# Moving the read of a pair's shift and two value projections in a fused attention kernel

### Which function is being tuned?

```python
x = x + proj(attention(qkv(group_norm(x))))   # x: (16, 192, 32, 32), float32
# group_norm: 32 groups of 6 channels over the 1024 positions
qkv = einsum('bnc,oc->bno', xt, qkv_w)         # 6 heads of 32, N = 1024 tokens
attn = softmax(einsum('bhnd,bhmd->bhnm', q, k) * 32 ** -0.5, axis=-1)
out = einsum('bhnm,bhmd->bhnd', attn, v)
out = einsum('bnc,oc->bno', out, proj_w) + proj_b
```

### What was edited?

VectorE reads a shift in the slot of its transpose, ahead of the fourth row maximum (unit 3), where it read it at the start of the next slot. SP moves the divided heads of the second and third pair one slot later (6 and 14 in place of 5 and 13), behind the transfer of the shift, which stays in slots 6 and 14. The value projections at slots 11 and 14 go to 9 and 11, so slot 9 gets a fill and slot 14 has none.

```diff
-V_SLOTS = (7, 8, 11, 14)
+V_SLOTS = (7, 8, 9, 11)
...
-MOVED = (23, 21, 21)
+MOVED = (23, 22, 22)
...
+SHIFT_UNIT = 3
...
             def step(st):
                 for s in range(SLOTS):
                     for u in range(SCORE_UNITS):
-                        if u == 0 and s > 0 and st.extra(s - 1) is not None:
+                        if u == 0 and s > 0 and st.extra(s - 1) is not None and st.extra(s - 1)[0] != "shift":
                             read(st, s - 1)
+                        if u == SHIFT_UNIT and st.extra(s) is not None and st.extra(s)[0] == "shift":
+                            read(st, s)
```

### What did one profiled run look like?

The page is one execution under the profiler, slowest core; times in us unless marked ns, Lnnn a source line. Parts: engine busy times, 40 slices in busy tenths (PEclk is TensorE's granted clock), DMA queues, the critical chain, the costliest instruction groups (busy, mean ns, idle before and its releaser), DMA issues.

```text
span 1516.4 us, 51069 instructions
## 1 busy us (share of the span) xinstructions
PE 1418.9 (94%) x22044; PEld 633.5 (42%) x22044; DVE 1160.5 (77%) x2008; ACT 1193.5 (79%) x1999; POOL 1314.8 (87%) x639
## 2 busy tenths in 40 slices
PE   3799999999999999999999999999999999999986
PEld 1234444444444444444444444444444444443321
DVE  4788878778787877878887788788778877877822
ACT  2278887978888797888978788797978879777774
POOL 4168998989999898998989899898989989888993
PEclk9799999999999999999999999999999999999998
DMA  3323151513515152251514226161432414142202
GB/s 107 65 48 82 38 114 45 108 37 86 94 58 114 45 102 43 82 98 58 114 45 96 49 66 114 58 107 32 100 65 66 86 45 93 28 98 43 65 23 84
DMA packets 88729, 110.02 MB, mean 73 GB/s; under 512 B 38968, under 2 KB 51384, under 8 KB 88504
## 3 DMA queue, kind: packets, MB, share of 16 engines
q1 hardware_dynamic: 88504, 106.76, 31.5%
HBM read 42.71 MB, written 13.14 MB: 37 GB/s over the span
## 4 chain that ended last, share of the span: by engine, by line
PE 53%; POOL 15%; DMA 10%; SPq 8%; ACT 8%; DVE 3%; issue 2%; DVEq 0%; POOLq 0%; ACTq 0%
PE max_ps L536 13%; PE scores_ps L536 13%; PE heads_ps L656 12%; PE extra_ps L536 8%; POOL prob_pairs L866 7%; PE extra_ps L614 6%; POOL prob_pairs L872 5%; DMA sums_spread<-sums_sb 5%; SPq L428 4%; ACT probs L799 4%; DMA inv_sb<-inv_rows 2%; SPq L494 2%; DVE half_max L965 1%; POOL heads_lo L856 1%; DMA q_stack<-shift_rows 1%
## 5 line engine op out<-in xcount | busy, mean ns | idle before, releaser
L965 DVE TENSOR_REDUCE half_max<-max_ps 128x1 f32<-128x512 f32 x1536 | 984.6, 684 | 237.0 <-PE max_ps L536 222.0
L799 ACT ACTIVATE probs<-scores_ps,exp_scale 128x512 f32<-128x512 f32 x1536 | 969.1, 696 | 193.0 <-PE scores_ps L536 181.8
L866 POOL TENSOR_TENSOR prob_pairs<-probs 128x1024 f32<-128x1024 f32 x380 | 893.0, 2375 | 111.3 <-ACT probs L799 110.7
L536 PE MATMUL scores_ps<-q_stack,k_stack 98*32 98x512 f16 x6144 | 618.1, 382 | 22.2 <-ACT probs L799 14.1
L536 PE MATMUL max_ps<-k_stack,q_stack 96*32 96x512 f16 x6144 | 622.8, 385 | 10.2 <-DVE half_max L965 5.0
L656 PE MATMUL heads_ps<-probs,v_sb 128*32 128x512 f32 x3072 | 405.1, 595 | 2.5 <-ACT probs L799 1.0
L536 PEld LDWEIGHTS max_ps<-k_stack,q_stack 96*32 96x32 f16 x6144 | 180.0, 97 | 228.3 <-DVE half_max L965 80.7
L536 PEld LDWEIGHTS scores_ps<-q_stack,k_stack 98*32 98x32 f16 x6144 | 181.4, 97 | 218.0 <-ACT probs L799 77.0
L872 POOL TENSOR_TENSOR prob_pairs<-prob_pairs 128x1024 f32<-128x1024 f32 x96 | 226.2, 2379 | 0.0
L614 PE MATMUL extra_ps<-prob_pairs,ones 128*32 128x512 f32 x1128 | 139.6, 592 | 0.0
L656 PEld LDWEIGHTS heads_ps<-probs,v_sb 128*32 128x32 f32 x3072 | 100.7, 111 | 70.6 <-issue 15.1
(11 more groups left out here) (139 smaller groups left out, 937.3 us busy)
## 6 DMA issues: line engine op xcount, KB each, us to landing
q_stack<-qk_hi SPq DMA_DIRECT2D x96, 128.0 KB, 4.0
k_stack<-qk_hi SPq DMA_DIRECT2D x96, 128.0 KB, 5.1
inv_sb<-inv_rows SPq DMA_DIRECT2D x47, 256.0 KB
x_sb<-x SPq DMA_DIRECT2D x16, 512.0 KB, 6.6
x_sb<-x SPq DMA_DIRECT2D x32, 256.0 KB, 8.0
x_res<-x SPq DMA_DIRECT2D x16, 512.0 KB, 3.8
out<-x_res SPq DMA_DIRECT2D x15, 512.0 KB, 3.3
q_stack<-qk_lo SPq DMA_DIRECT2D x48, 128.0 KB, 4.0
```

The lines of the kernel that those rows point to most:

```text
L536: last = pe.matmul(to[at:at + D, :], weights[:, at:at + D], moving, start=start, stop=stop)
L799: nc.scalar.activation(probs[:, a, s % RING, HALF * half:HALF * (half + 1)], scores_ps[:, u_bank(s, u), :], ACT.Exp, scale=exp_scale[:, 0: ...
L866: nc.gpsimd.tensor_tensor(prob_pairs[:, a, q, :], probs[:, a, (s - 1) % RING, :], probs[:, a, s % RING, :], ALU.add).then_inc(pairs_added, 1)
L965: nc.vector.tensor_reduce(half_max[:, a, tile, half:half + 1], max_ps[:, bank, :], AX_X, ALU.max).then_inc(max_read[bank], 1)
```

### What were the times without the change?

| what | before |
|---|---|
| median of 3 runs | 1518.55 us |
| profiled execution | 1518.21 us |
| its span | 1516.4 us |
| TensorE matmuls busy | 1418.9 us (94%) |
| VectorE busy | 1160.5 us (77%) |
| ScalarE busy | 1193.5 us (79%) |
| GpSimd busy | 1314.8 us (87%) |
| granted TensorE clock, mean | 0.987 |

### What was predicted before the run?

TensorE was taken to set the end, its matmuls filling 94% of the span. Terms of 17 + 7 + 5 = 29 us, a third back as waits for exps, left about 20 us gained: 1498 us, range 1483 to 1513 us.

### Faster or slower?

Faster: a run takes 1.6% less time than it did.

| what | before | after |
|---|---|---|
| median | 1517.59 us (4 runs) | 1494.13 us (4 runs, 1492.6 to 1497.24) |
| ratio to before | | 0.9844, interval 0.9811 to 0.9877 |
| span of the profiled execution | 1516.4 us | 1490.8 us |

What follows compares the result with a forecast made beforehand.

Steps and rivals of the forecast that it cites:

- The bank held by the late read: Slot 14: VectorE reads the shift only after waiting for sums_spread, holding the shared PSUM bank; reading earlier gains 17 us.
- The shift's transfer behind the heads: Pair's scores: SP issued four moves of heads before the shift's transfer; sending the shift first gains 7 us.
- The value projection in slot 9's idle time: Slot 9: the moved projection lands where matmuls waited 0.42 us for ScalarE's exps; 6 us over fifteen steps, counted as 5.
- the emptied slot 14 as a second reason why the bank wait would go: Slot 14: besides the earlier read, nothing fills the bank there after the change; part of the 17 us term.
- A third given back as waits for exps: TensorE, no longer waiting for the bank, waits more for exps: a third of 29 us lost, about 20 us gained.
- the third term: Slot 9: the value projection moved there fills time in which matmuls waited for exps, counted as 5 us.
- the forecast of 20 us gained: Whole kernel: terms of 17, 7 and 5 us sum to 29 us, less a third returned as waits for exps.
- The way to be slower: Slots 9 to 12: late exps and GpSimd pair sums lose 1 us net in fifteen steps, 1534 us; over 1% slower 0.05.

### Why the forecast of 1498 us held, and which of its steps did not

**The main cause.** The shift of the third pair went from its transpose (slot 13) to the scores that use it (slot 16) past two unrelated waits. VectorE read it behind its wait for the softmax sums' transfer, which held the shared bank and so TensorE's slot 14. SP issued it behind the divided heads, for which it waited on GpSimd, and this held the scores at the end of slot 15. Each of the two gives a little under half of the gain, and both together all of it: with the early read alone the kernel took 1509.3 us (ratio 0.9925), with the heads moved later alone 1510.0 us (0.9928), with both and the value projections left where they were 1494.0 us (0.9826), which is the time of the full change (1494.1 us, 0.9844) within the intervals. In the kernel before SP issued the shift 6.0 to 7.1 us after the transpose in twelve of fifteen steps; in the changed one it issued it 1.9 us after in all. In the five of fifteen steps of the kernel before in which VectorE did not read it late (2.02 us after the transpose), slot 14 took 3.43 to 3.44 us; in the other ten, with the read 2.8 to 5.2 us after, it took 4.1 to 8.0 us.

**The bank held by the late read, taken as 17 us.** This held. On top of the heads moved later, the early read took the ratio from 0.9928 to 0.9826, 1.0% of 1521 us or about 15.5 us. To price it from the 13.6 us of matmul waits plus their hidden tails, and not from the 43.3 us of weight-load waits, was sound. Alone, the early read was worth about 11 us, with 7 to 16 us in its interval: slot 14 fell by 0.85 us and slot 15 grew by 0.37 us, because an earlier TensorE met the late transfer of the shift.

**The shift's transfer behind the heads, taken as 7 us.** The mechanism was right and the size probably too small. With the heads moved later alone the kernel took 1510.0 us against 1520.8 us, a ratio of 0.9928 or 11 us, with 7 to 15 us in its interval. By slots, in one trace, it is 0.49 us in slot 15, 0.09 in slot 7 and 0.08 in slot 14 of each of fifteen steps, some 10 us.

**The value projection in slot 9's idle time, counted as 5 us.** This step failed. Slot 9 does take in a projection for only 0.13 us. But the time it left behind was not free to take: slot 14 without it waits for VectorE, which had six row maxima to do back to back (3.61 us in one step), so it takes 3.691 us empty and 3.835 us with the projection, on average. With the other two parts in place the value slots changed the time by nothing that was measured (1494.0 us without them, 1494.1 us with them; the intervals of the two ratios would hide some 5 us, the slots of the two traces differ by 1 us over fifteen steps). Alone they gave 0.28%, interval 0.05 to 0.5%; the matmuls' wait for the bank (13.6 us) turned into one for row maxima (17.3 us), and TensorE ran at its lower clock level for 23.9 us between 100 and 1450 us, 6.8 before. The forecast also gave the emptied slot 14 as a second reason why the bank wait would go; it only did a part of what the early read does anyway.

**A third given back as waits for exps.** This failed too. Matmuls waited less for exps after the change (2.4 us; 8.1 us in the same stretch before), and weight loads of scores 32.8 us, 57.6 before. With only the early read and the later heads, the matmuls' wait for exps stayed at 7.9 us: freeing the bank and the shift brought none of it. What came back, with the value slots, was a wait for row maxima (8.0 us of matmuls, 0.8 before), and it is what made the third term worthless. So the forecast of 20 us gained met a measured 23.5 us by errors that cancel, which is luck in part: it allowed 5 us for the value slots, which gave none, and 9 us for waits that did not come, and it was some 4 us short on the transfer. (The single terms as measured, 15.5 and 11 us, add up to 26.5 us, within the 19 to 29 us of the change's interval.)

**The way to be slower** (late exps and late pair sums in slots 9 to 12) did not occur: these slots changed by +0.13, 0.00, -0.09 and -0.16 us on average over the steps.

**What set the late read's cost.** The kernel before, with only the load of a later image moved from slot 10 to 16, lost both VectorE's wait for the sums (17.2 us) and the matmuls' wait for the bank (13.6 us), and slot 14 fell from 4.651 to 3.437 us. So the sums' transfer was what the late read stood behind. Over the steps this gained only 0.32 us each, 5 us, since the matmuls' wait for the shift grew from 6.4 to 18.2 us and slots 15 and 16 took 0.86 and 0.18 us more: the second of the two waits was still there. Ahead of the steps the same edit lost 5.4 us, as VectorE waited 9.24 us for an early image that it also loaded later, and so the kernel as a whole gained nothing (ratio 0.9999). The late load together with the later heads was not tried. The Trainium skill, page "DMA: Bandwidth & Descriptors", section "Queues, rings and completion order", says that the descriptors that one engine issues are consumed in ring order on each DMA engine. The traces agree so far as the 8 KB of the sums took 8.9 us on average behind the loads of x and six stack transfers (9.84 us in the step above 744 us, issued 3.9 us after the end of SP's last issue for x), 5.3 us behind the stack transfers alone, and 1.9 us in slot 18; no run here shows the order within a ring by itself.

### What carries over to other kernels?

When a value goes from engine to engine under a deadline (here transpose, read, transfer, next pair's scores), follow it hop by hop and ask at each hop what stands ahead of it in that engine's program; free all hops together, since one freed alone can hand a part of its gain to the next. With the read freed alone, slot 14 gave 0.85 us and slot 15 took back 0.37; with the sums' wait removed, slot 14 gave 1.21 us and slots 15 and 16 took back 1.04. In whole times the ratio was 0.9925 and 0.9928 with one hop freed and 0.9826 with two; two singles multiplied would give 0.9854, so the difference lies within the noise there and shows only by slots. Filling an idle place with work taken from another pays only if the place it leaves is paced by that engine: look at what the emptied slot would wait for next. Price such a wait of TensorE by its matmuls and not by its weight loads, which run ahead: 13.6 us of matmul waits and 43.3 us of weight-load waits stood for about 15.5 us of time. Before an edit is used to test one wait, look at what else it moves: the later load that removed the sums' wait cost 5.4 us ahead of the steps.

### What did the runs show of the hardware?

SP waits in its own order: with the early read alone, a shift that VectorE had ready at 747.7 us was issued at 751.83 us, behind a wait for GpSimd (its `heads_lo` ended at 749.33 us) and four issues of 0.51 to 0.60 us. The Trainium skill, page "Perfetto Trace Analysis", section "DMA Instruction — HWDGE (DVE, Sync)", says that the profile's span of such an instruction leaves out both the wait for the semaphore and the movement of the data. The trace agrees: the span shown is 1.23 us for two issues, while the scores started 3.94 us after the first of them began.

Some stalls of TensorE were followed by a lower granted clock. In the kernel before this was so after stalls of 2.80 and 2.44 us and not after one of 2.31 us; with the early read alone it was so after one of 1.73 us. With the value slots alone, matmuls stood 2.88 us for row maxima before 847.06 us. The timeline, and then the stretch behind it (length, busy time of PE, PEld, DVE, ACT, POOL, then the clock):

```profile
847.06 0.62 PE L536 MATMUL max_ps<-k_stack,q_stack 96*32 96x512 f16 x4 [2.88 <-DVE half_max L965]
```

```profile
847.00:855.00 8.00, 7.94 (x84) 2.85 (x88) 4.46 (x9) 3.40 (x6) 4.99 (x3) 0.60 0.20 51
855.00:862.00 7.00, 7.00 (x112) 3.31 (x108) 6.02 (x11) 6.02 (x11) 4.71 (x3) 1.00 0.02 5
```

A mean of 0.60 is the lower level, 1.2 GHz, for most of the stretch. The mean clock of that kernel's profiled execution was 0.981, 0.987 before and 0.988 after. Between 100 and 1450 us it was at the lower level for 23.9 us, against 6.8 us before and 10.2 us after, so the gain of the change does not come from the clock. With the value slots alone slot 15 grew by 0.55 us in each step, 8.3 us in all. By an estimate from its trace some 6 us of that are the clock: 13.6 us of these slots ran at the lower level, 0.8 before, with matmuls 0.43 us apart in place of 0.22. The other 2.2 us are the longer wait for the shift (8.6 us of matmuls, 6.4 before).
